# Fewer idle products, a row normalised by ScalarE, a bias added by GpSimd and a moved zero key, in an eight-core transformer layer

### What does this kernel compute?

```python
def _ln(x, g, b):                      # _layernorm is the same without g and b
    m = jnp.mean(x, axis=-1, keepdims=True)
    v = jnp.mean((x - m) ** 2, axis=-1, keepdims=True)
    return (x - m) / jnp.sqrt(v + 1e-5) * g + b

# cross attention, no scale in the scores
q, k, v = _layernorm(x) @ Wq + bq, ctx @ Wk + bk, ctx @ Wv + bv
x1 = x + softmax(q @ k.T) @ v
# linear attention with a zero key in front
xn = _layernorm(x1)
Q, K, V = _ln(xn @ Wq + bq, ..), _ln(xn @ Wk + bk, ..), _ln(xn @ Wv + bv, ..)
phi_Q, phi_K = tanh(Q @ Wfq + bfq) + 1, tanh([0; K] @ Wfk + bfk) + 1
out = ratio of phi_Q (phi_K * score)^T [0; V] to phi_Q sum(phi_K * score), by head
a = _ln(out, ga, ba)
h = a + (gelu(a @ W1 + b1) @ W2 + b2)
x2 = x1 + h + xn                       # the inner block adds its own input
# experts on _layernorm(x2): gates by 8 rounds of Sinkhorn, top 8 of 64 tokens for
# each of 8 experts, each expert a 512x512 product scattered back to its tokens
```

### What was edited?

- The idle products in the opening go from 18 to 12 and from 8 to 6.
- The second tile of x1 is normalised by ScalarE as `scale * x + bias`; GpSimd first makes the bias, minus mean times rstd (`x1_shift`). The low part of unit 6 moves behind the statistics of that tile in VectorE's program.
- The output bias of the MLP, b2, no longer enters PSUM by a TensorE product. It comes as a row broadcast to all partitions, with a DMA of its own (`in_rows[3]`), and GpSimd adds it to `res`. The gathered experts' weights, which are loaded over `rows`, now also wait for `res_ready`.
- The zero key is made later in VectorE's program, between `lows(11)` and `query_map(1)`.
- The transposes of the attended values of tile 0 come ahead of the product that adds the value bias.
- `max` and `max_index` read the transposed gates in PSUM; the copy to SBUF is gone.

```diff
@@ sync
+            row_part(3)
...
                     for t in range(T):
                         sp.wait_ge(norm_ready["o"], t + 1)
+                        sp.wait_ge(res_ready, t + 1)
@@ gpsimd
             rsqrt("x1", 1)
+            pool.wait_ge(rstd_ready["x1"], 2)
+            pool.tensor_scalar(x1_shift[:, :], mv["x1"][:, 1, 0:1], rstd["x1"][:, 1:2], -1.0, ALU.mult, ALU.mult)\
+                .then_inc(x1_shift_ready, 1)
             low_part(pool, 7, 1).then_inc(lo_pool, 1)
...
+            pool.wait_ge(in_rows[3], 16)
             for t in range(T):
+                pool.wait_ge(xn_added[t], 1)
+                b2_added = edge(pool.tensor_tensor(res[:, t, :], res[:, t, :], row["b2"], ALU.add))
                 rsqrt("o", t)
@@ scalar
             norm_high("x1", 0)
             highs(7)
+            act.wait_ge(x1_shift_ready, 1)
+            act.activation(xn[:, 1, :], bank(5), ACT.Identity, scale=rstd["x1"][:, 1:2], bias=x1_shift[:, :])\
+                .then_inc(norm_ready["x1"], 1)
             norm_high("x1", 1)
@@ vector
-            dve.wait_ge(tanh_0, 1)
-            after(edge(dve.tensor_scalar(phi0[:, :], phi0[:, :], 1.0, None, ALU.add)))
-            zk_done = edge(dve.tensor_tensor(zero_key[:, :, :], bc(phi0[:, :], 2, [P, DC, HC]),
-                                             bc(c["block_mask"][:, P:KVW], 1, [P, DC, HC]), ALU.mult))
...
             norm_low("x1", 0)
-            lows(6)
             wait_tile(dve, "x_v", 1)
             dve.tensor_tensor(bank(5), bank(5), res[:, 1, :], ALU.add).then_inc(x1_ready, 1)
             dve.wait_ge(x1_ready, 1)
             stats("x1", 1, bank(5))
-            norm("x1", 1, xn[:, 1, :], bank(5))
+            lows(6)
...
             lows(11)
+            dve.wait_ge(tanh_0, 1)
+            after(edge(dve.tensor_scalar(phi0[:, :], phi0[:, :], 1.0, None, ALU.add)))
+            zk_done = edge(dve.tensor_tensor(zero_key[:, :, :], bc(phi0[:, :], 2, [P, DC, HC]),
+                                             bc(c["block_mask"][:, P:KVW], 1, [P, DC, HC]), ALU.mult))
             query_map(1)
...
-            after(edge(dve.tensor_copy(gates_t[0:R], bank(0)[0:R, 0:P])))
             for b in range(BPT):
-                v = edge(dve.max(top_v[0:R, b, :], gates_t[0:R, b * NQ:(b + 1) * NQ]))
+                v = edge(dve.max(top_v[0:R, b, :], bank(0)[0:R, b * NQ:(b + 1) * NQ]))
@@ tensor
-            keep_clock(18)
+            keep_clock(12)
             pe.wait_ge(in_ident, 16)
             x_transposes("x", 0, xn)
             keep_clock(3)
             x_transposes("x", 1, xn)
-            keep_clock(8)
+            keep_clock(6)
...
+            attended_transposes(0)
             add_bias(bank(4), "x_bv", first=False)
-            attended_transposes(0)
...
-            for t in range(T):
-                add_bias(bank(2 + t), "b2")
```

More of the change, by code:

```diff
@@ L65 @@
 CONST_WIDTH = _at
-ROWS = ["gq", "gk", "gv", "betav", "ga", "ba"]
-BIASES = ["x_bv", "bq", "bk", "bv", "bfk", "b2", "betaq", "betak"]
+ROWS = ["gq", "gk", "gv", "betav", "ga", "ba", "b2"]
+BIASES = ["x_bv", "bq", "bk", "bv", "bfk", "betaq", "betak"]
 COLS = ["x_bq", "x_bk", "bfq", "bfk"]
@@ L192, in build @@
         s0 = sb("s0", [P, T])
+        x1_shift = sb("x1_shift", [P, 1])
         amax = sb("amax", [P, T, 2])
@@ L273, in build @@
         in_x = [sem(f"in_x{t}") for t in range(T)]
-        ROW_PARTS = 3
+        ROW_PARTS = 4
         in_rows = [sem(f"in_rows{n}") for n in range(ROW_PARTS)]
@@ L286, in build @@
         dve_chain, pool_chain = sem("dve_chain"), sem("pool_chain")
+        x1_shift_ready = sem("x1_shift_ready")
         zeroed, idle_ready, eps_set, sel_ready = sem("zeroed"), sem("idle_ready"), sem("eps_set"), sem("sel_ready")
@@ L389, in row_part @@
             def row_part(n):
-                sp.dma_start(rows[:, 2 * n:2 * n + 2, :], d["rows"][2 * n:2 * n + 2].partition_broadcast(P)).then_inc(in_rows[n], 16)
+                some = slice(2 * n, min(2 * n + 2, len(ROWS)))
+                sp.dma_start(rows[:, some, :], d["rows"][some].partition_broadcast(P)).then_inc(in_rows[n], 16)
             for u in range(4, 8):
@@ L477, in _ @@
                 pool.wait_ge(norm_ready["o"], t + 1)
-                pool.wait_ge(xn_added[t], 1)
+                pool.wait_ge(pool_chain, b2_added)
                 pool.tensor_tensor(res[:, t, :], res[:, t, :], on[:, t, :], ALU.add).then_inc(res_ready, 1)
@@ L1031, in _ @@
             dve.wait_ge(gates_mm, 1)
-            after(edge(dve.tensor_copy(gates_t[0:R], bank(0)[0:R, 0:P])))
             for b in range(BPT):
-                v = edge(dve.max(top_v[0:R, b, :], gates_t[0:R, b * NQ:(b + 1) * NQ]))
+                v = edge(dve.max(top_v[0:R, b, :], bank(0)[0:R, b * NQ:(b + 1) * NQ]))
             after(v)
             for b in range(BPT):
-                v = edge(dve.max_index(top_i[0:R, b, :], top_v[0:R, b, :], gates_t[0:R, b * NQ:(b + 1) * NQ]))
+                v = edge(dve.max_index(top_i[0:R, b, :], top_v[0:R, b, :], bank(0)[0:R, b * NQ:(b + 1) * NQ]))
             after(v)
@@ L1355, in down @@
                 last = u == MLP_UNITS - 1
-                ins = moving(U_W2[u], bank(2 + t), lambda l, k: gT[:, u % G_SLOTS, l, k, tile_cols(t)], last=last, between=between)
+                ins = moving(U_W2[u], bank(2 + t), lambda l, k: gT[:, u % G_SLOTS, l, k, tile_cols(t)],
+                             first=(u == 0), last=last, between=between)
                 if t == T - 1:
```

### What does the profiler show before the change?

The page is one execution under the profiler, slowest core; times in us unless marked ns, Lnnn a source line. Parts: engine busy times, 40 slices in busy tenths (PEclk is TensorE's granted clock), DMA queues, the critical chain, the costliest instruction groups (busy, mean ns, idle before and its releaser), DMA issues.

```text
span 181.7 us, 2769 instructions; the slowest of 8 cores (178.0 to 181.7 us)
## 1 busy us (share of the span) xinstructions
PE 170.9 (94%) x1031; PEld 134.0 (74%) x1031; DVE 114.9 (63%) x240; ACT 83.6 (46%) x150; POOL 56.5 (31%) x57
## 2 busy tenths in 40 slices
PE   7999988897999998988989999999999999999992
PEld 2489835475789976865879978998988788877641
DVE  2463145888987557559453076998888946567913
ACT  2183327380564935443031799977785131211220
POOL 1328013587166254851070005752701010000000
PEclk9999999999999999999996999998898999999999
DMA  5999999999966361632009825699789000000003
GB/s 129 232 337 295 329 330 320 265 353 285 273 232 229 118 205 59 206 118 109 0 8 264 303 54 184 160 306 309 264 235 339 14 0 0 0 0 4 0 0 115
DMA packets 9101, 31.72 MB, mean 175 GB/s; under 512 B 1144, under 2 KB 1528, under 8 KB 8832
## 3 DMA queue, kind: packets, MB, share of 16 engines
q1 hardware_dynamic: 9088, 31.55, 55.4%
HBM read 31.02 MB, written 0.52 MB: 174 GB/s over the span
## 4 chain that ended last, share of the span: by engine, by line
PE 77%; DVE 9%; ACT 7%; issue 3%; POOL 2%; DVEq 0%; ACTq 0%
PE banks L1153 33%; PE banks L1121 13%; PE banks L1372 6%; PE banks L1089 5%; PE banks L1093 3%; ACT ring L496 3%; PE banks L1505 2%; PE banks L1232 2%; DVE ring L353 2%; DVE bn_all L720 2%; POOL ring L359 1%; ACT area L664 1%; PE banks L1132 1%; PE banks L1245 1%; PE banks L1428 1%
## 5 line engine op out<-in xcount | busy, mean ns | idle before, releaser
L359 POOL TENSOR_TENSOR ring<-stage,ring 128x512 fp32r<-128x512 f32 x32 | 45.4, 1441 | 53.6 <-ACT ring L496 44.6
L1153 PE MATMUL banks<-ring,xT 128*128 128x512 f32 x144 | 36.9, 399 | 0.0
L496 ACT CAST ring<-stage 128x1024 fp32r<-128x1024 f32 x35 | 35.9, 1051 | 0.2
L1153 PEld LDWEIGHTS banks<-ring,xT 128*128 128x128 f32 x144 | 26.2, 188 | 6.2 <-issue 1.2
L353 DVE TENSOR_TENSOR ring<-stage,ring 128x1024 fp32r<-128x1024 f32 x20 | 27.1, 1376 | 1.3 <-ACT ring L496 1.0
L1153 PE MATMUL banks<-ring,gT 128*128 128x512 f32 x96 | 24.9, 408 | 0.2
L1121 PEld LDWEIGHTS banks<-xT,ring 128*128 128x128 f32 x168 | 21.6, 197 | 0.6
L1121 PE MATMUL banks<-xT,ring 128*128 128x256 f32 x168 | 21.9, 289 | 0.0
L1153 PEld LDWEIGHTS banks<-ring,gT 128*128 128x128 f32 x96 | 18.2, 197 | 4.5 <-POOL ring L359 0.6
L989 DVE TENSOR_TENSOR gT<-area,gT 128x512 fp32r<-128x512 f32 x8 | 8.5, 1062 | 10.5 <-ACT gT L670 10.5
L503 ACT CAST xT<-banks 128x256 fp32r<-128x256 f32 x16 | 5.2, 376 | 18.7 <-PE banks L1093 18.7
(11 more groups left out here) (190 smaller groups left out, 236.6 us busy)
## 6 DMA issues: line engine op xcount, KB each, us to landing
stage<-in_weights SPq DMA_DIRECT2D x42, 512.0 KB, 7.0
area<-in_ctxT SPq DMA_DIRECT2D x4, 512.0 KB, 11.0
area<-in_ctx SPq DMA_DIRECT2D x2, 1024.0 KB, 17.3
rows<-in_weights SPq DMA_DIRECT2D x4, 512.0 KB, 7.7
rows<-in_rows SPq DMA_DIRECT2D x3, 512.0 KB, 22.1
res<-in_x SPq DMA_DIRECT2D x2, 256.0 KB, 3.1
cst<-in_consts SPq DMA_DIRECT2D x1, 469.5 KB, 17.1
out<-res SPq DMA_DIRECT2D x1, 256.0 KB, 2.1
```

The source lines that it names most:

```text
L359: return eng.tensor_tensor(half(u, 1)[:, f], stage[:, u % STAGES, f], half(u, 0)[:, f].bitcast(fp32), ALU.subtract)
L496: act.copy(half(u, 0), stage[:, u % STAGES, :]).then_inc(hi_split, 1)
L1153: ins = pe.matmul(out_, x(l, k), half(u, w)[:, k * D:(k + 1) * D], start=(first and k == 0 and n == 0), stop=(last and k == 1 and n == len ...
```

### How long did it take before?

| what | value |
|---|---|
| time, median of 3 | 182.67 us |
| profiled execution, its own time | 183.56 us |
| its span (slowest core, 6); the cores | 181.7 us; 178.0 to 181.7 us |
| granted TensorE clock by core | 0.974 (core 6) to 1.0 |
| busy on core 6: PE, DVE, ACT, POOL | 170.9, 114.9, 83.6, 56.5 us |
| share of the chain of waits: PE, DVE, ACT | 77%, 9%, 7% |
| TensorE busy from 48.00 to 64.00 us | 16.00 us |
| zero key on DVE (lines 803, 804): start, busy | 32.75 us, 0.16 and 1.15 us |
| statistics of x1, tile 0, on DVE: start | 34.20 us |
| end of the value product of tile 0, in the chain | 34.16 us |
| wait of PE for the bias (line 1132): until, idle | 30.61 us, 0.52 us |
| copy of the gates out of PSUM (line 1032) | 0.28 us |
| GpSimd idle before the two `rstd_o` powers | 3.13 and 7.57 us |

### Faster or slower?

New time over old: 0.9932, so faster.

In 15 executions the changed kernel took 180.91 us (median), the kernel before 182.45 us in 15 on the same chips; the ratio is 0.9932, 95% interval 0.9905 to 0.9959, or 1.2 us (0.7 to 1.7) of 182.5. Ratios leave out disturbed executions: here one of 196.87 us, and among the experiments' runs 198.25 us of the kernel before and 183.05, 196.52, 196.85 and 195.95 us. So the changed kernel is faster, by less than half of the 2.9 us that were forecast.

A forecast was written before the change was run, and what follows sets the result against it. TensorE was taken to bound the kernel, with 77% of the chain of waits. The terms summed to 3.1 us, less 0.3 us for waits that earlier stages meet, giving 179.8 us, range 178.3 to 181.6.

The forecast's parts named there:

- The opening: Start of the kernel: fewer idle products start the first transposes 1.6 to 1.8 us earlier; booked at 1.6 us altogether.
- The second tile of x1: TensorE's waits of 1.11 and 0.38 us for the normalised and query tiles nearly go; booked at 1.1 us.
- The value bias: Before the product adding the value bias, tile 0's transposes fill part of TensorE's 0.52 us wait; 0.2 us.
- The zero key: Moved later in VectorE's program, it frees VectorE without bringing the end forward, and meets slack at its new place.
- The MLP's bias: Two bias products of 0.71 us go, but TensorE mostly waits instead; 0.1 us. GpSimd's additions fall in its idle time.
- The gates' copy: Removing the copy of the transposed gates to SBUF was booked at 0.1 us.
- The other side: Clock rises later or falls, half the first projection at 1.2 GHz, costing some 3 us: 184.2 us; chance of slower 0.06.

### Why was the prediction wrong?

The main cause of the outcome: the change brought 1.2 us and not the 2.9 that were forecast, because two terms of the sum were too large. The opening was booked at 1.6 us and gave 0.6; the second tile of x1 was booked at 1.1 us and gave 0.4. The direction and the place of both were right. The time itself, 180.91 us, lay inside the range that was given, 178.3 to 181.6, since the range allowed for much of this. (The forecast's own sum, 182.67 less 3.1 plus 0.3, is 179.9 us and not 179.8.) A core is called undisturbed below where its mean granted clock was 0.997 or more.

**The opening.** It was said that cutting 18 idle products to 12 starts the first transposes 1.6 to 1.8 us earlier. That was read from core 6, where they started at 7.96 us, and it was the latest core: on the eight cores they started from 6.64 to 7.96 us, as the idle products went over from 0.43 to 0.21 us each at different moments, between 4.5 and 7.1 us. With 12 of them they start at 6.28 to 6.93 us, on seven of eight cores bound by the normalised tile. The query projection started at 10.31 us on the median core before and 9.70 after. With only the idle products cut the kernel took 181.14 us, and its undisturbed cores ended 0.5 us earlier than before; with the rest of the change but the old idle products it was 0.5 us again. The cut of 8 products to 6 gave 0.1 us, as ScalarE's casts fill that time.

**The second tile of x1.** It was said that both waits in front of TensorE, 1.11 and 0.38 us, would nearly go once VectorE's low part stood behind the statistics. The 0.38 us did go, but the 1.11 us only shrank to 0.85. The statistics came 2.7 us earlier, but their next reader is GpSimd, which the prediction counted with only one more small operation. In the changed kernel its power started 0.9 us late behind a low part of its own, and ran 1.54 us instead of 0.55 beside VectorE's low part, which had been moved to just this moment. The stretch from the q projection to the query feature projection took 17.60 us before and 17.21 changed. With the power put in front of GpSimd's low part, the transposes came 1.0 us earlier, but the stretch still took 16.98 us, for the power of the query tile then stood behind 2.5 us of low part. With that low part left out as well, it took 16.24 us. So the wait moved from VectorE to GpSimd. With VectorE's low part left out instead, and GpSimd's kept, the power took 0.55 us, all of GpSimd's work behind it came 0.9 us earlier, and the stretch took 16.08 us. So the gain is held back by the two low parts together: they and the powers take turns in this stage, and leaving out either one frees 0.7 to 0.9 us.

The Trainium skill, "SBUF — State Buffer", section "Who interferes with whom", says that the SBUF ports which the two engines share are an exclusive lock, that a VectorE instruction with two SBUF inputs contends with a GpSimd instruction that reads SBUF, and that the order of issue decides which one waits. The trace agrees: in the kernel with the power in front, VectorE's subtraction ran from 38.59 to 39.77 us, GpSimd's power began at 38.76 and ended at 40.19, 0.4 us after it.

**The value bias.** Forecast 0.2 us from putting the transposes in TensorE's wait of 0.52 us; the stretch went from 1.87 to 1.65 us. Right.

**The zero key.** Forecast to meet slack at its new place. From the feature projection to the transposes of attention's output it is 28.67 us before and 28.68 after. Right.

**The MLP's bias.** Forecast 0.1 us, as TensorE would wait instead; it gave nothing. TensorE was busy 0.47 us less between 102 and 115 us and idled that much more, and from the table load to the transposes of x2 the undisturbed cores took 33.98 to 34.00 us in both. The additions of GpSimd fell in its idle time, as forecast.

**The gates' copy.** Forecast 0.1 us; nothing came. The stretch in which it stood took 30.78 us before and after. TensorE had nine other products to run meanwhile (157.5 to 159.8 us on core 1 of the changed kernel), so VectorE's 0.28 us were not on the path that set the end.

**The other side.** A clock that rises later or falls behind the shorter idle run was named as the way to 184.2 us, at a chance of 0.06. It took the granted clock of 1.0 in the opening for the speed there; the early idle products ran at half of it in both kernels. The first projection took 6.1 us before and after, so the rise came in time. A fall did come on one core of the changed kernel's profile, in the products behind the first projection: 24 products took 4.62 instead of 3.12 us at a granted clock of 0.79 from 16 to 24 us, behind a wait for a late weight unit. In the kernel before two cores read 0.85 in that stretch, and with the old idle products put back none fell there; whether the shorter opening brings such a fall is not shown.

**The sum.** The terms as measured, 0.6 + 0.2 + 0.4, make the 1.2 us of the ratio, and the undisturbed cores end 1.0 us earlier. The ratio mixes two kinds of executions: where no core's clock fell, the kernel before took 181.0 us and the changed one 179.9 and 180.2 us in its two; where one fell, 182.6 and 180.9 us. So falls cost the changed kernel less, by some 0.7 us, which no term of the forecast held and no run here explains.

### What carries over to other kernels?

Before a wait in the opening is booked, look at the same instruction on all cores: the slowest core's row can show the largest wait, here 1.3 us above the smallest, and the others gain less. When work is moved off one engine, follow the value to its next reader and read that engine's list: what stands in front of the small operation, and whether a large VectorE operation on SBUF runs beside a GpSimd one at that time. Work taken from an engine that soon waits for another, like the two bias products or the copy here, gave nothing.

### What did the runs show of the hardware?

Where the clock of one core falls, that core sets the time of the kernel. In 10 of 32 executions of the kernel before, no core was below 0.997, and the times were 180.62 to 181.12 us; in the other 22 one to three cores had a clock of 0.991, the slowest ended at 180.3 to 180.8 us instead of 179.2 at most, and the times were 182.23 to 182.78 us. Nothing lies between. Where it happens is seen in the first MLP products, on core 6 of the kernel before (granted clock 0.86 from 90 to 102 us):

```profile
93.02 0.96 PE L1350 MATMUL banks<-cols,cst 128*128 128x8 f32 x8
93.84 0.63 PE L1093 MATMUL banks<-cst,area 128*128 128x128 f32 x4
95.02 4.80 PE L1372 MATMUL banks<-ring,xT 128*128 128x256 f32 x24 [0.55 <-ACT xT L503]
```

and on its core 1, the same products:

```profile
93.74 3.39 PE L1372 MATMUL banks<-ring,xT 128*128 128x256 f32 x24 [0.55 <-ACT xT L503]
```

The stream in front is the same, products of 8 columns, four transposes and a wait of 0.55 us, yet the 24 products take 4.80 us on one core and 3.39 on the other. Such a fall costs 1.4 us. It struck two cores in the profile before, none at this place in the changed kernel's, and three with GpSimd's power put in front; what picks the core stays open. In the changed kernel 12 of 14 executions had a core at 0.99, but there such cores ended at 178 to 180 us.

A GpSimd operation on one element per partition can take 0.55 or 1.5 us, and the longer one counts as busy. The blocking goes both ways: VectorE's subtraction of 128x1024 took 1.18 us with GpSimd's small power beside it, and 2.14 us where GpSimd's low part was already running (until 39.80 us, against a start at 38.74).
